# Order of the fold, the routing products and the bias products ahead of the value projections

**Profile.** The page is one execution under the profiler, slowest core; times in us unless marked ns, Lnnn a source line. Parts: engine busy times, 40 slices in busy tenths (PEclk is TensorE's granted clock), DMA queues, the critical chain, the costliest instruction groups (busy, mean ns, idle before and its releaser), DMA issues. The chain is left out here.

```text
span 376.2 us, 9199 instructions
## 1 busy us (share of the span) xinstructions
PE 342.3 (91%) x2594; PEld 322.1 (86%) x2594; DVE 281.9 (75%) x821; ACT 223.1 (59%) x519; POOL 193.7 (51%) x278
## 2 busy tenths in 40 slices
PE   8999999999999845999999999999999999999930
PEld 4778899999999734799999999999999999999930
DVE  4655467777777669259989889889889889889870
ACT  4665544444444302088878887887887887887800
POOL 1192000000100001557988887887887877886842
PEclk9999999999999995599999999999999999999985
DMA  8999943333332105146677666666666676676212
GB/s 252 339 348 354 406 133 104 102 102 102 115 102 70 43 30 219 34 141 224 172 183 231 149 220 190 149 221 182 153 229 182 149 224 178 153 230 166 30 15 28
DMA packets 29567, 62.58 MB, mean 166 GB/s; under 512 B 2464, under 2 KB 19710, under 8 KB 29424
## 3 DMA queue, kind: packets, MB, share of 16 engines
q1 hardware_dynamic: 22912, 53.74, 43.5%
q0 software_dynamic: 5568, 7.61, 11.1%
q10 hardware_dynamic: 1072, 1.05, 0.9%
HBM read 55.69 MB, written 6.71 MB: 166 GB/s over the span
## 5 line engine op out<-in xcount | busy, mean ns | idle before, releaser
L617 PE MATMUL psum<-xT_slot,w_now 128*128 128x128 f32 x928 | 111.6, 279 | 2.9 <-ACT xT_slot L1160 1.7
L617 PEld LDWEIGHTS psum<-xT_slot,w_now 128*128 128x128 f32 x928 | 107.2, 194 | 8.1 <-issue 4.8
L1255 POOL TENSOR_TENSOR rstd<-var,minus_half 128x1 f32<-128x1 f32 x40 | 55.6, 1390 | 94.9 <-DVE var L821 93.3
L1169 ACT ACTIVATE hT_sb<-psum,b_tiles 128x128 f32<-128x128 f32 x232 | 65.8, 366 | 30.2 <-PE psum L617 16.8
L1293 POOL TENSOR_TENSOR xb_slot<-x_slot,norm_sb 128x256 f32 (+1 forms) x29 | 47.7, 1645 | 5.9 <-PE psum L606 5.8
L1305 POOL DMA_INDIRECT out<-y_out,row_now x29 | 47.8, 1650 | 5.5 <-issue 5.5
L1286 POOL DMA_INDIRECT x_slot<-xf_rows,token_now x27 | 36.1, 1338 | 7.7 <-DVE y_out L965 7.3
L977 DVE TENSOR_TENSOR w_lo_even<-w_sb,w_hi_even 128x1024 fp32r<-128x1024 f32 x30 | 37.1, 1238 | 0.5 <-issue 0.5
L626 PE MATMUL psum<-w_hi_even,h_hi_even 128*128 128x256 f32 x120 | 35.1, 293 | 2.0 <-DVE h_lo_even L986 2.0
L1155 ACT ACTIVATE w_hi_even<-w_sb 128x2048 fp32r x15 | 28.7, 1912 | 11.7 <-POOL tile_expert_i L1275 5.1
L961 DVE SCALAR_TENSOR_TENSOR y_mid<-y_mid,rstd,norm_sb 128x256 f32<-128x256 f32 x29 | 21.7, 748 | 18.0 <-POOL rstd L1255 18.0
(11 more groups left out here) (185 smaller groups left out, 811.2 us busy)
## 6 DMA issues: line engine op xcount, KB each, us to landing
w_now<-w SPq DMA_DIRECT2D x29, 1024.0 KB, 5.2
w_sb<-w SPq DMA_DIRECT2D x8, 1024.0 KB, 12.0
adj_sb<-adj SPq DMA_DIRECT2D x10, 677.0 KB, 4.3
norm_sb<-norm_rows SPq DMA_DIRECT2D x1, 3072.0 KB, 16.8
out<-x_res SPq DMA_DIRECT2D x11, 128.0 KB
xf_rows<-xf_now SPq DMA_DIRECT2D x10, 128.0 KB
x_res<-x SPq DMA_DIRECT2D x3, 256.0 KB, 5.1
wqk_sb<-wqk ACTq DMA_DIRECT2D x1, 516.0 KB, 4.0
```

Of the source, the lines that this page charges most:

```text
L617: m = pe.matmul(psum[:, 2 * u + b, f * P:(f + 1) * P], w1_now[:, u, c, at:at + P], xT_slot[:, c, :], start=(c == 0), stop=(c == DC - 1))
L1169: m = act.activation(hT_sb[:, c * P:(c + 1) * P], psum[:, 2 * u + b, f * P:(f + 1) * P], ACT.Relu, bias=bias[:, c:c + 1])
L1255: pool.tensor_tensor(rstd2[:], var2[:], minus_half[:, 0:1], ALU.pow).then_inc(done, 1)
```

**Timings so far.**

| | before |
|---|---|
| median of three runs | 379.63 us |
| the profiled execution's own time | 378.04 us |
| its span in the profile | 376.2 us |
| TensorE matmul busy | 342.3 us (91%) |
| VectorE busy | 281.9 us (75%) |
| ScalarE busy | 223.1 us (59%) |
| GpSimd busy | 193.7 us (51%) |

**Computes.**

```python
x1 = x + attn(layernorm(x))          # q, k, v projections, softmax(q @ k.T / 16 + 2 * adj) @ v
logits = layernorm(x1) @ router_w    # top 2 of 8, softmax of the two gives the gates
for e in range(8):
    h = relu(xf @ w1[e] + b1[e]) @ w2[e] + b2[e]
    out += gate[e] * layernorm_e(xf + h)
```

**Change tried.** On TensorE the bias products get a function of their own and are issued behind values 0, the two idle matmuls behind the routing products are gone, and values 0 waits for route_ready, no longer for fold_ready. On ScalarE and VectorE the split of the fold is cut in two: take_fold (qk and the shift column) is issued ahead, take_route (the routed columns) behind it, and ScalarE's copies of the biases come behind its values 0. VectorE centres the router ahead of the third moments, finds the third shift ahead of take_xT(2), and the fourth behind take_xT(3). The load of b1 into the place of the query and key weights waits for bias_ready.

```diff
--- before.py
+++ after.py
@@ -240,6 +240,9 @@
         norm_ready = sem("norm_ready")
         wv_hi_ready = sem("wv_hi_ready")
         fold_done = sem("fold_done")
+        biases_done = sem("biases_done")
+        route_hi_ready = sem("route_hi_ready")
+        route_ready = sem("route_ready")
         fold_hi_ready = sem("fold_hi_ready")
         fold_ready = sem("fold_ready")
         bias_ready = sem("bias_ready")
@@ -362,7 +365,7 @@
                     .then_inc(w2_loaded, 16)
             sp.dma_start(norm_sb[:].rearrange("p e a d -> p (e a d)"), norm_rows.rearrange("(o e) a d -> o (e a d)", o=1)
                          .broadcast_to((P, E * 3 * D))).then_inc(norm_loaded, 16)
-            sp.wait_ge(fold_ready, 1)
+            sp.wait_ge(bias_ready, 1)
             sp.dma_start(b1_rows[:], b1).then_inc(b1_loaded, 16)
 
             def store_tile(t, rows):
@@ -440,14 +443,18 @@
                     m = pe.matmul(psum[:, 3, 0:E], minus_half[:, 0:1].broadcast_to((P, P)), router[:, c, :],
                                   start=(c == 0), stop=(c == DC - 1))
                 m.then_inc(colsum_done, 1)
+
+            def fold_biases():
+
                 for a in range(DC):
                     at = slice(a * P, (a + 1) * P)
                     for o in range(DC):
                         pe.matmul(psum[:, 4, a:a + 1], wqk_sb[:, 1, o, at], wqk_sb[:, 0, o, D:D + 1],
                                   start=(o == 0), stop=(o == DC - 1))
                 for o in range(DC):
-                    pe.matmul(psum[:, 4, DC:DC + 1], wqk_sb[:, 0, o, D:D + 1].broadcast_to((P, P)),
-                              wqk_sb[:, 1, o, D:D + 1], start=(o == 0), stop=(o == DC - 1))
+                    m = pe.matmul(psum[:, 4, DC:DC + 1], wqk_sb[:, 0, o, D:D + 1].broadcast_to((P, P)),
+                                  wqk_sb[:, 1, o, D:D + 1], start=(o == 0), stop=(o == DC - 1))
+                m.then_inc(biases_done, 1)
 
             def route_values():
 
@@ -494,10 +501,11 @@
             turn_xn(1)
             turn_xn(2)
             route_values()
-            keep_busy(2)
-            pe.wait_ge(fold_ready, 1)
+            pe.wait_ge(route_ready, 1)
             for t in range(T - 2):
                 values(t)
+                if t == 0:
+                    fold_biases()
                 if t + 3 < T:
                     turn_xn(t + 3)
                 if t % CHUNKS_PER_BANK == CHUNKS_PER_BANK - 1:
@@ -698,13 +706,17 @@
             def take_fold():
 
                 dve.wait_ge(fold_hi_ready, 1)
-                dve.tensor_tensor(wv_lo[:, :, AT_U:AT_U + E], psum[:, 4, 32:32 + DC * E].rearrange("p (c e) -> p c e", c=DC),
-                                  wv_hi[:, :, AT_U:AT_U + E].bitcast(F32), ALU.subtract)
-                dve.tensor_tensor(wv_lo[:, :, AT_W:AT_W + E], wrc[:], wv_hi[:, :, AT_W:AT_W + E].bitcast(F32), ALU.subtract)
                 dve.scalar_tensor_tensor(wv_lo[:, :, AT_SHIFT], psum[:, 5:5 + DC, D], QK_SCALE,
                                          wv_hi[:, :, AT_SHIFT].bitcast(F32), ALU.mult, ALU.subtract)
                 dve.scalar_tensor_tensor(qk_lo[:], psum[:, 5:5 + DC, 0:D], QK_SCALE,
                                          qk_hi[:].bitcast(F32), ALU.mult, ALU.subtract).then_inc(fold_ready, 1)
+
+            def take_route():
+
+                dve.wait_ge(route_hi_ready, 1)
+                dve.tensor_tensor(wv_lo[:, :, AT_W:AT_W + E], wrc[:], wv_hi[:, :, AT_W:AT_W + E].bitcast(F32), ALU.subtract)
+                dve.tensor_tensor(wv_lo[:, :, AT_U:AT_U + E], psum[:, 4, 32:32 + DC * E].rearrange("p (c e) -> p c e", c=DC),
+                                  wv_hi[:, :, AT_U:AT_U + E].bitcast(F32), ALU.subtract).then_inc(route_ready, 1)
 
             def take_v(t):
                 dve.wait_ge(v_hi_ready, t + 1)
@@ -732,18 +744,19 @@
             find_shift(1)
             take_xT(0)
             split_wv()
+            centre_router()
             dve.wait_ge(x34_loaded, 16)
             find_moments(2)
-            centre_router()
+            take_fold()
             take_xT(1)
+            find_shift(2)
             take_xT(2)
-            take_fold()
-            find_shift(2)
+            take_route()
             dve.wait_ge(x57_loaded, 16)
             find_moments(3)
             take_v(0)
+            take_xT(3)
             find_shift(3)
-            take_xT(3)
             take_v(1)
             take_xT(4)
             dve.wait_ge(x_loaded, 32)
@@ -1048,14 +1061,22 @@
 
             def take_fold():
 
+                act.wait_ge(colsum_done, 1)
+                act.activation(wv_hi[:, :, AT_SHIFT], psum[:, 5:5 + DC, D], ACT.Copy, scale=QK_SCALE)
+                act.activation(qk_hi[:], psum[:, 5:5 + DC, 0:D], ACT.Copy, scale=QK_SCALE).then_inc(fold_hi_ready, 1)
+
+            def take_route():
+
                 act.wait_ge(wrc_ready, 1)
                 act.activation(wv_hi[:, :, AT_W:AT_W + E], wrc[:], ACT.Copy)
                 act.wait_ge(fold_done, 1)
                 act.activation(wv_hi[:, :, AT_U:AT_U + E], psum[:, 4, 32:32 + DC * E].rearrange("p (c e) -> p c e", c=DC),
-                               ACT.Copy)
-                act.activation(wv_hi[:, :, AT_SHIFT], psum[:, 5:5 + DC, D], ACT.Copy, scale=QK_SCALE)
-                act.activation(qk_hi[:], psum[:, 5:5 + DC, 0:D], ACT.Copy, scale=QK_SCALE).then_inc(fold_hi_ready, 1)
-                act.wait_ge(fold_ready, 1)
+                               ACT.Copy).then_inc(route_hi_ready, 1)
+
+            def take_biases():
+
+                act.wait_ge(route_ready, 1)
+                act.wait_ge(biases_done, 1)
                 act.activation(bv_logit[:], psum[:, 4, 16:16 + E], ACT.Copy)
                 act.activation(q_bias[:], psum[:, 4, 0:DC], ACT.Copy, scale=QK_SCALE)
                 act.activation(bias_dot[:], psum[:, 4, DC:DC + 1], ACT.Copy, scale=QK_SCALE).then_inc(bias_ready, 1)
@@ -1077,12 +1098,15 @@
             split_wv()
             normalise(1)
             normalise(2)
+            take_fold()
             take_xnT(1)
             take_xnT(2)
-            take_fold()
             normalise(3)
+            take_route()
             for t in range(T - 2):
                 take_v(t)
+                if t == 0:
+                    take_biases()
                 if t + 4 < T:
                     normalise(t + 4)
                 if t + 3 < T:
```

**Predicted.** A chain through four engines sets the pace until the first values, then TensorE, almost without a gap. Values 1 starting later gave 1.2 minus 0.2 us of absorbed slack, about 1.0 us later: 380.6 us, range 379.3 to 382.6.

**After the run.** New time over old: 1.0067, so slower.

| | before | after |
|---|---|---|
| median of 13 runs each | 379.52 us | 381.47 us |
| lowest to highest | 378.06 to 381.08 | 380.88 to 383.09 |
| ratio, 95% interval | | 1.0067 (1.0048 to 1.0086) |
| span of the profiled execution | 376.2 us | 379.5 us |
| first query product (TensorE) | 18.14 us | 20.95 us |

The change made the kernel slower by 0.67%: the means of the 13 executions differ by 2.55 us, the medians by 1.95 us. The two traced executions took 378.04 and 381.30 us, which is 3.26 us apart, since the traced one of the kernel before is among its faster ones.

What follows compares the result with a forecast made beforehand.

Steps and rivals of the forecast that it cites:

- The slower case: TensorE's clock falls between 10.7 and 12.9 us; values at half rate cost 1.8 us more, 382.4 us; slower by over 0.5%: 0.23.
- The two idle matmuls cost nothing: TensorE ahead of the values: removing two idle matmuls, 1.96 us ending just as the low part was ready, changes no time.
- the likeliest case: Whole kernel: about 1.0 us later, 380.6 us; chance of ending within 0.5% of before 0.72.
- Half rate for some four us, 1.8 us more: TensorE's values: if the clock falls, they run at half rate for some four us, costing 1.8 us more, 382.4 us.
- First values at about 12.9 us: Start of the first value tile on TensorE, behind the fourth normalisation and routed columns: 12.9 us, 0.6 us earlier than before.
- Bias products between values 0 and 1 bring the kernel about 1.0 us net: TensorE: values 1 wait for bias copies, start at 15.7 instead of 14.53 us; 1.2 minus 0.2 us slack, 1.0 us later.
- Carried to the end: From the values onward: the net delay of about 1.0 us persists to the kernel's end.

**Why the time was in the range, but not for the reason given.**

The main cause of the loss is TensorE's clock. The change removed two idle 512-column matmuls that had stood between the routing products and the values. They cost no time, and without them the granted clock fell from 1.00 to 0.50 from about 13.7 to 20.5 us. With nothing but these two matmuls put back into the changed kernel, the clock stayed at 1.00, the first query product came at 18.42 instead of 20.95 us and the kernel took 378.60 instead of 381.47 us: 2.87 us of the median, more than the whole loss of 1.95 us between the medians before and after. In the traces these two kernels are 2.53 us apart at the first query product and 2.71 us at the first ranking product behind attention.

- **The forecast** was 380.6 us (379.3 to 382.6), most likely within 0.5% of before, with 0.23 for slower by over 0.5%. Measured: 381.47 us, slower by 0.67% (interval 0.48 to 0.86), in the range, but beyond the 0.5% that was thought most likely, though the interval just reaches it.
- **That the figure came as near as 0.9 us is partly luck.** The forecast took 1.0 us for the moved bias products and nothing for the clock. The traces show 0.28 us and 2.53 us at the first query product. The slower case was added up as 1.0 plus 1.8 us, and its sum of 2.8 us meets the measured 2.81 us only because one term was too large by as much as the other was too small.
- **"The two idle matmuls cost nothing"**: right for their time, since values 0 start at 12.38 us with them or without them in the changed kernel. The step that failed is counting only their time in the likeliest case: what they did for the clock was put into the one sentence on how it might end slower. That sentence named the right event, a fall to half clock behind narrow products and a gap. The gap in the changed kernel was 1.74 us; it need not be so long, since with the bias products back ahead of it and 0.64 us of gap the clock fell too.
- **"Half rate for some four us, 1.8 us more"**: the low stretch lasted about 6.8 us and cost 2.53 us at the first query product. It was undersized because the bias products lie in it: with them put back ahead of the routing products, and still no idle matmul, the low stretch ran only from about 13.2 to 16.6 us and the first query product came at 18.72 us. The longer gap is not the reason: the kernel before without its idle matmuls had a gap of 1.78 us and no bias products behind it, and its low stretch lasted 3.4 us as well.
- **"First values at about 12.9 us"**: they came at 12.38 us, 1.14 us earlier than before instead of 0.6. The shift that the fourth normalisation waits for was ready sooner (ScalarE began the normalisation at 11.25 us, not 11.6), and ScalarE's copies of the routed columns began at 11.76 us, before the normalisation's own end at 11.85 us.
- **"Bias products between values 0 and 1 bring the kernel about 1.0 us net"**: the mechanism was right and the size was off. At full clock, idle matmuls back, values 1 started at 15.20 us (15.7 forecast, 14.53 before), so 0.67 us late, and the first query product only 0.28 us late: 0.39 us, not 0.2, was made up in the value tiles behind them. The products themselves were sized rightly: with the clock kept they took 1.26 us from their first start to the next work (1.25 forecast). In the trace before it was 1.34 us (8.52 to 9.86), so that reading was 0.1 us short.
- **Part of that delay is the copies, not the products.** With the products ahead and one idle matmul, values 1 still waited 0.56 us for ScalarE's bias copies, which the change put behind its values 0, and started 1.89 us after values 0 (1.01 us before the change, 2.82 us with products and copies both behind).
- **"Carried to the end"**: right. The 2.81 us of the first query product are 2.79 us at the first ranking product behind attention. Small delays are less exact: the 0.28 us with the idle matmuls put back are 0.08 us there. The spans of the profiled executions differ by 3.3 us; the rest comes with a second stretch of low clock, around the routing, that ended at 163.9 instead of 160.0 us: the second turning of the experts' input behind it starts 3.25 us later (165.65 against 162.40 us). It does not take the early fall to make that stretch longer: in the run with the bias products ahead and one idle matmul, which has no early fall, it lasted 23.9 us as in the changed kernel, against 20.5 us before. Why it differs is open.
- The Trainium skill, page "TensorE: Matmul & The Clock Gate", section "What's actually happening", says that the clock is gated to one of two levels by how busy TensorE has recently been. The trace agrees as far as it shows: 0.50 and 1.00 are the levels, and the changed kernel with and without the idle matmuls back shows the one and the other.
- The Trainium skill, same page, section "HAM oscillation — how this bites in real kernels", puts the fall down to waits in which TensorE stands idle. In the run with the bias products ahead and no idle matmuls the gap was 0.64 us and the clock fell all the same, so here the measurement decides: so short a wait behind narrow products was enough, and with it filled by one idle matmul the clock stayed at 1.00.
- Value matmuls start 0.13 us apart at full clock and 0.23 us apart in the low stretch. The Trainium skill, same page, section "Wait — 56ns, not 53.3ns?", has matmuls start apart by their columns over the clock, plus a small fixed part at full clock; an estimate from it for 274 columns is 117 and 228 ns. The traces agree at the low level and are a little above it at the high one.

**What to carry to other kernels.**

A matmul into nowhere that the profile shows as free may be holding up the clock; before it is removed, look at what else TensorE does between the last wide product and the next dense stage, and read the granted clock of the windows behind it, since the busy share looks perfect at half clock. Narrow products moved out of a sparse stretch should not be put into the start of a dense one: at full clock that cost 0.58 us here at the first query product, and 2.23 us where the clock fell. If the filler stands in a wait that exists anyway, as here, it costs nothing (values 0 at 12.38 us with and without).

**What the runs showed that was not expected.**

The kernel before is itself not steady in its clock, though its trace shows no fall in the first stage. Of its 31 executions, 12 had a mean granted clock of 0.949 or 0.950 and took 379.56 to 380.15 us, and the eight at 0.957 or 0.958 took 377.61 to 378.85 us. All ten of the changed kernel with the idle matmuls back had 0.956 to 0.958 and took 377.46 to 379.07 us. So its median, 0.9 us below the kernel before, is no gain of the change: at 0.957 or 0.958 alone its mean is 378.51 us and that of the kernel before 378.11 us, and in the two traces its first query product comes 0.28 us later. All 13 executions of the changed kernel had 0.949 or less (those at 0.941 took 382.61 to 383.09 us, those at 0.948 or 0.949 took 380.88 to 381.13 us). Only one of them was traced, so that each had the early fall is likely but not shown. Where in the slower executions of the kernel before the clock was low is not known, since none of them was traced.

The time of the early fall also moved between kernels: about 13.2 us with the bias products ahead and no idle matmuls, 13.7 us in the changed kernel and 14.3 us in the kernel before without its idle matmuls, while the values started at 12.62, 12.38 and 13.79 us. In all three the values started at full clock and lost it 0.5 to 1.3 us later, so a full clock at the first dense matmul does not mean that it will last.
